# Second attention: the vector step in six groups instead of nine, heads' roots four tiles ahead

### What does this kernel compute?

```python
x = x + _L1_attn_ref(_layernorm(x, axis=-1), ...)
# inside, with h its normalised input:
q = split(h @ Wq.T + bq); k = split(h @ Wk.T + bk); v = split(h @ Wv.T + bv)
q = _apply_rope(_rmsnorm(q, norm_w), cos, sin)
k = _apply_rope(_rmsnorm(k, norm_w), cos, sin)
scores = jnp.einsum('bqhd,bkhd->bhqk', q, k)
pattern = jnp.square(scores / D_HEAD) * causal
z = jnp.einsum('bhqk,bkhd->bqhd', pattern, v).reshape(B, S, D_MODEL)
return h + z @ Wo.T * SCALE
```

### What was edited?

The heads' roots move one tile ahead, so that the scaling of a tile stands one step behind its Newton iteration and no longer in the same step. All work ahead of it moves a tile ahead too: additions of the experts, layer norms, projection, sums of squares and roots. The reciprocals of the heads get a slot for each of four tiles. With scaling, turning and addition in the first three groups, DVE's step needs six drains. The layer norm's reciprocal moves from the second group to the first. The pieces that were in the last four groups are put into two: up to the new state in one, the moments and the heads' reciprocals in the other. Counts in waits and the other engines' distances follow by one. One more turn of steps stands at the beginning.

The core of DVE's part of the diff:

```diff
-        hrec = sb("hrec", [P, 3, 2 * H])
+        hrec = sb("hrec", [P, 6, 2 * H])
...
                     stage(-1, add_attention)
-                    stage(3, newton_heads(0))
-                    stage(8, add_expert(0))
+                    stage(9, add_expert(0))
+                    stage(4, newton_heads(0))
+                    stage(3, scale_heads)
+                    inverse()
                     routes(stage, 0)
                     v.drain()
-                    stage(3, newton_heads(1))
-                    stage(8, add_expert(1))
-                    stage(2, product0a)
-                    inverse()
+                    stage(4, newton_heads(1))
+                    stage(9, add_expert(1))
+                    stage(3, turn)
+                    newton_both(0)
                     routes(stage, 1)
                     v.drain()
-                    stage(3, newton_heads(2))
-                    newton_both(0)
-                    stage(2, product0b)
+                    stage(4, newton_heads(2))
+                    stage(3, add_turned)
+                    newton_both(1)
+                    stage(2, product0a)
                     routes(stage, 2)
                     v.drain()
-                    stage(3, scale_heads)
-                    newton_both(1)
+                    newton_both(2)
+                    stage(2, product0b)
                     routes(stage, 3)
                     v.drain()
-                    stage(3, turn)
-                    newton_both(2)
                     routes(stage, 4)
-                    v.drain()
-                    stage(3, add_turned)
                     stage(-2, normalise2)
-                    stage(7, normalise1)
+                    stage(8, normalise1)
                     stage(2, products)
-                    v.drain()
-                    stage(4, sum_squares)
-                    stage(8, stats1)
+                    stage(5, sum_squares)
+                    stage(9, stats1)
                     stage(3, sum_k)
-                    v.drain()
                     stage(-1, stats2)
-                    stage(8, moments1)
                     stage(0, new_state)
                     v.drain()
+                    stage(9, moments1)
                     stage(-1, moments2)
-                    stage(4, inverse_heads)
+                    stage(5, inverse_heads)
                     v.drain()
```

And on the other engines:

```diff
-                    stage(9, load_got)
+                    stage(10, load_got)
...
-                        need(g, s("a1_ln1"), i, t + 7)
+                        need(g, s("a1_ln1"), i, t + 8)
...
-                    stage(4, root_heads)
+                    stage(5, root_heads)
...
-                    stage(6, copy_x1)
-                    stage(5, copy_qkv)
+                    stage(7, copy_x1)
+                    stage(6, copy_qkv)
...
-                        need(pe, s("a1_xT"), i, t + 5)
+                        need(pe, s("a1_xT"), i, t + 6)
...
-                    stage(6, flip_x1)
+                    stage(7, flip_x1)
...
-                    stage(5, qkv)
+                    stage(6, qkv)
```

More of the change, by code:

```diff
@@ L773, in roots @@
                     def roots():
-                        if not isinstance(i, int) or 0 <= T * i + r + 8 < TOKENS // P + 9:
-                            need(a, s("a1_mv"), i, r + 9)
+                        if not isinstance(i, int) or 0 <= T * i + r + 9 < TOKENS // P + 10:
+                            need(a, s("a1_mv"), i, r + 10)
                             need(a, s("a1_var2"), i, r)
@@ L857, in body @@
                 stream(i, step)
-            each_body(body)
+            each_body(body, -2)
             a.wait_ge(s("a1_idx2"), SEQS)
@@ L1167, in newton @@
             def newton(work, a_, eps, scale, k):
-                r, e1, e2 = work[:, 0], work[:, 1], work[:, 2]
+                r, e1, e2 = work
                 if k == 0:
@@ L1178, in step @@
                 def step(r, stage):
-                    layernorms = not isinstance(i, int) or 0 <= T * i + r + 7 < TOKENS // P + 9
+                    layernorms = not isinstance(i, int) or 0 <= T * i + r + 8 < TOKENS // P + 10
                     def row(i, t):
@@ L1199, in moments1 @@
                     def moments1(i, t):
-                        v.bn_aggr(moments[:, t % 2, 0, :], bn1[:, t % 2, :]).then_inc(s("a1_mv"), 1)
+                        v.bn_aggr(moments[:, (t + 1) % 2, 0, :], bn1[:, t % 2, :]).then_inc(s("a1_mv"), 1)
                     def inverse():
                         if layernorms:
-                            wait_earlier(v, s("a1_std"), T * i + r + 8)
+                            wait_earlier(v, s("a1_std"), T * i + r + 9)
                             v.reciprocal(recs[:, 0, :], stds[:, (r + 1) % 2, :])
@@ L1208, in newton_both @@
                         if layernorms:
-                            newton(recs, moments[:, (r + 1) % 2, :, 1], EPS, 1, k)
+                            newton((recs[:, 0], recs[:, 1], recs[:, 2]), moments[:, (r + 1) % 2, :, 1], EPS, 1, k)
                     def normalise1(i, t):
                         need(v, s("a1_res"), i, t - T + 1)
-                        v.tensor_scalar(xn[:, t, :], row(i, t), moments[:, t % 2, 0, 0:1], recs[:, 0, 0:1],
+                        v.tensor_scalar(xn[:, t, :], row(i, t), moments[:, (t + 1) % 2, 0, 0:1], recs[:, 0, 0:1],
                                         ALU.subtract, ALU.mult).then_inc(s("a1_ln1"), 1)
@@ L1223, in inverse_heads @@
                         need(v, s("a1_hstd"), i, t + 1)
-                        v.reciprocal(hrec[:, 0, :], hstd[:, t % 4, :])
+                        v.reciprocal(hrec[:, t % 4, :], hstd[:, t % 4, :])
                     def newton_heads(k):
-                        return lambda i, t: newton(hrec, hsum[:, t % 4, :], DH * 2.0 ** -23, DH, k)
+                        return lambda i, t: newton((hrec[:, t % 4, :], hrec[:, 4, :], hrec[:, 5, :]), hsum[:, t % 4, :],
+                                                   DH * 2.0 ** -23, DH, k)
                     def scale_heads(i, t):
                         v.tensor_tensor(heads_of(qk[:, t, :]), heads_of(qk[:, t, :]),
-                                        hrec[:, 0, :].unsqueeze(2).broadcast_to([P, 2 * H, DH]), ALU.mult)
+                                        hrec[:, t % 4, :].unsqueeze(2).broadcast_to([P, 2 * H, DH]), ALU.mult)
                     def turn(i, t):
@@ L1656, in qkv @@
                         need(pe, s("a1_qv"), i, t)
-                        wait_earlier(pe, s("a1_scopy"), min((T * i + t - 13) // T, SEQS))
+                        wait_earlier(pe, s("a1_scopy"), min((T * i + t - 14) // T, SEQS))
                         pe.matmul(banks[4][:, 0:3 * D], x1T[:, t, :], WA[1][:, 0:3 * D], start=True, stop=True)\
@@ L1680, in flip_x1 @@
                         need(pe, s("a1_xT"), i, t)
-                        need(pe, s("a1_sqr"), i, t - 4)
+                        need(pe, s("a1_sqr"), i, t - 5)
                         pe.transpose(banks[2][:, 0:P], xn[:, t, :], ident).then_inc(s("a1_t1"), 1)
@@ L1705, in sums @@
                     if t == T - 1:
-                        need(pe, s("a1_qv"), i, t + 13)
+                        need(pe, s("a1_qv"), i, t + 14)
                         routing_sums(banks[4], 3 * D, s("a1_mask2"), i, s("a1_sums"))
```

### What did one profiled run look like?

The page is one execution under the profiler, slowest core; times in us unless marked ns, Lnnn a source line. Parts: engine busy times, 40 slices in busy tenths (PEclk is TensorE's granted clock), DMA queues, the critical chain, the costliest instruction groups (busy, mean ns, idle before and its releaser), DMA issues.

```text
span 1473.5 us, 40659 instructions
## 1 busy us (share of the span) xinstructions
PE 1245.0 (84%) x13472; PEld 1018.1 (69%) x13472; DVE 945.1 (64%) x3875; ACT 749.6 (51%) x2287; POOL 709.1 (48%) x679
## 2 busy tenths in 40 slices
PE   2787787569999938898888988888699999999997
PEld 1565565458899816665655656566489999999986
DVE  6788887534555568888888889887442222222278
ACT  1344343212222338887887878887444444444443
POOL 1034465675666613334555565564652555555400
PEclk9889787699999959999999999999799999999999
DMA  4101111355666410111111111110255777777565
GB/s 137 28 25 35 34 43 41 104 154 160 194 183 185 137 43 15 30 28 36 44 46 44 42 45 46 42 39 28 60 125 155 228 229 231 226 230 224 156 195 166
DMA packets 147654, 155.19 MB, mean 105 GB/s; under 512 B 19719, under 2 KB 120337, under 8 KB 147496
## 3 DMA queue, kind: packets, MB, share of 16 engines
q1 hardware_dynamic: 130088, 119.30, 29.8%
q0 software_dynamic: 17408, 33.87, 6.8%
HBM read 108.47 MB, written 46.70 MB: 105 GB/s over the span
## 4 chain that ended last, share of the span: by engine, by line
PE 41%; DVE 33%; DVEq 10%; issue 8%; ACT 3%; DMA 2%; SPq 2%; POOL 1%; POOLq 0%; ACTq 0%
PE bank L1452 17%; PE bank L1464 14%; DVE WT L1258 2%; PE bank L1436 2%; DVE X L1192 2%; DVE hsum L1219 2%; DVE qk L1230 2%; DVEq L1322 2%; DVE X L1159 1%; PE bank L1501 1%; DVE scaled L1241 1%; DVE xn L967 1%; DVE turned L1238 1%; DVE qk L980 1%; DVE xn L1214 1%
## 5 line engine op out<-in xcount | busy, mean ns | idle before, releaser
L628 POOL DMA_INDIRECT ys<-YT,spot x288 | 283.1, 983 | 229.9 <-DVE YT L1065 151.0
L1452 PE MATMUL bank<-XC,WT 128*128 128x256 f32 x1152 | 277.6, 385 | 2.9 <-DVE XC L1098 2.9
L648 POOL TENSOR_SCALAR_AFFINE_SELECT score<-score 128x2048 f32<-128x2048 f32 x64 | 144.9, 2263 | 225.4 <-DVE xn L1214 167.2
L1452 PEld LDWEIGHTS bank<-XC,WT 128*128 128x128 f32 x1152 | 210.9, 193 | 27.2 <-DVE XC L1098 3.8
L616 POOL DMA_INDIRECT xs<-xn,idx x128 | 123.1, 962 | 173.3 <-DVE idx L357 134.5
L694 ACT ACTIVATE HT<-bank,WT 128x256 f32<-128x256 f32 x288 | 120.7, 470 | 148.0 <-PE bank L1452 146.2
L1065 DVE TENSOR_TENSOR YT<-bank,BT 128x256 f32<-128x256 f32 x144 | 60.5, 420 | 202.9 <-PE bank L1464 202.6
L692 ACT ACTIVATE SG<-bank,WT 128x256 f32<-128x256 f32 x144 | 60.4, 471 | 177.2 <-PE bank L1452 177.2
L1464 PEld LDWEIGHTS bank<-WT,HT 128*128 128x128 f32 x1152 | 139.9, 192 | 3.7
L662 POOL DMA_INDIRECT xs<-xn,idx x128 | 125.3, 979 | 34.0 <-issue 31.8
L1464 PE MATMUL bank<-WT,HT 128*128 128x128 f32 x1152 | 140.2, 275 | 0.0
(11 more groups left out here) (241 smaller groups left out, 2665.8 us busy)
## 6 DMA issues: line engine op xcount, KB each, us to landing
WT<-w_exp SPq DMA_DIRECT2D x72, 514.5 KB, 3.3
XT<-xs SPq DMA_DIRECT2D x144, 130.0 KB, 2.4
WT<-w_exp SPq DMA_DIRECT2D x72, 258.5 KB, 2.7
got<-ys SPq DMA_DIRECT2D x64, 128.0 KB, 2.8
BT<-b_out SPq DMA_DIRECT2D x73, 64.0 KB, 3.5
ys<-YT,spot POOLq DMA_INDIRECT x288
X<-x_in SPq DMA_DIRECT2D x8, 512.0 KB, 4.2
xs<-xn,idx POOLq DMA_INDIRECT x256, 2.4
```

The source lines that it names most:

```text
L628: g.indirect_dma_start(ys[n], bass.IndirectOffsetOnAxis(spot[m][:, a_:a_ + 1], 0), YT[m][:, a_, :], None, bounds_check=2 * TOKENS - 1, oob ...
L648: g.affine_select(out=all_scores, in_=all_scores, compare_op=ALU.is_ge, fill=0.0, base=0, pattern=[[0, H], [1, P]], channel_multiplier=-1)\
L1452: last = pe.matmul(hp[:, c, :], own[:, P * cc:P * (cc + 1)], XC[u], start=True, stop=True)
```

### How long did it take before?

| | us |
|---|---|
| median of three runs | 1472.29 |
| the profiled execution | 1475.28 |
| its span, first to last instruction | 1473.5 |
| DVE busy | 945.1 (64%) |
| PE busy | 1245.0 (84%) |
| ACT busy | 749.6 (51%) |
| POOL busy | 709.1 (48%) |

### What was expected?

DVE was taken to pace the second attention, plain steps only 0.07 us above the ring of PE and ACT. Waits 16.5, plain steps 1, clock 5.5 and ramp 0 gave 23 us back: 1449.5 us, from 1440 to 1466.

### Faster or slower?

The edit saved 1.6% of the run time.

The changed kernel took 1449.87 us, the median of four runs (1448.69 to 1455.73), where the kernel before took 1474.48 beside it (four runs, 1469.65 to 1478.29): a ratio of 0.9837, with a 95% interval from 0.9811 to 0.9862. Measured again later, beside the last experiments, it took 1455.27 (four runs, 1453.02 to 1458.03), where before took 1472.67: 0.9875 [0.9842, 0.9908]. The forecast was 1449.5, from 1440 to 1466. Its profiled execution took 1448.69 us with a span of 1446.6, against 1475.28 and 1473.5.

The account below looks back on a forecast made before the run.

Parts of the forecast that it names:

- Three drains fewer: DVE's step in the second attention: each drain removed worth 0.16 us, three 0.48, a plain step 7.44 to 6.96 us.
- Against the ring: Plain steps become bound at 7.37 us by PE and ACT waiting on each other in turn; DVE waits 0.4 us.
- Routing steps: Steps in which DVE also does routing: 8.18 to 7.70 us, with about 0.4 us of waiting left per sequence.
- The longest step: DVE's longest step with routing: 9.31 to 8.38 us, ACT's longest wait 2.03 to 1.2 us.
- Sum of the waits: ACT's waits for DVE's sums of squares: 1.6 us per routing sequence instead of 4.8; 16.5 of 26.1 us come back.
- The clock: TensorE's granted clock no longer falls to half after the longest steps: 5.5 us back, between 0 and 8.8.
- the clock still falls: Rival: TensorE's clock keeps falling after the longest steps, the 5.5 us do not come, 1455 us; chance 0.12.
- The ramp: One more step at the start of the second attention: cost at 0, between -1 and +2.8 us.
- The mask: POOL's mask beside DVE's step: room shrinks from 0.54 to 0.22 us, cost at 0; rival of collision 1490 us, chance 0.09.
- drains cost nothing: Rival: DVE's step stays 7.44 us and only the longer start is left, 1475 us; chance 0.05.

Follow-up runs that it names:

- a_nine: The changed kernel with three drains put back, new order kept: 1468.71 us, 0.9978 of the kernel before.
- b_eight: The kernel before with one drain fewer, the new state placed ahead of the first moments: 1460.66 us, 0.9929 of the kernel before.
- after_again: The changed kernel measured once more, unaltered, beside the last experiments: 1455.27 us.
- c_sums: The changed kernel with the four routing pieces that use the copied sums one group later: 1441.25 us, 0.9767 of the kernel before.
- c_again: The changed kernel with the routing sums' pieces one group later, measured again beside the changed kernel: 1440.40 us, 0.9778 of the kernel before.
- h_all: The changed kernel with routing sums a group later, POOL's mask also awaiting the second normalisation, and ACT's turned-rows copy ahead of the heads' roots: 1441.87 us.
- i_both: The changed kernel with the routing sums' pieces one group later and POOL's mask also waiting for DVE's second normalisation: 1442.47 us.
- b_sums: The kernel before with the routing sums' pieces one group later and nothing else: 1468.96 us, 0.9970 of the kernel before.
- e_late: The changed kernel with POOL's mask waiting for DVE's sum of squares of the same step instead of its normalisation: 1458.38 us in a single run.
- d_gate: The changed kernel with POOL's mask also waiting for DVE's second normalisation of the same step: 1448.46 us, 0.9815 of the kernel before.

### Why the prediction came out as it did

The total came out within 1 us of the forecast in the first measurement and 6 us above it in the second. Not all of its steps held.

- *Three drains fewer.* 6.96 us forecast, 6.98 measured. The 0.16 us for a drain held where work stands on both sides of it (0.19 and 0.16 in a_nine), not at an empty group, 0.04. So the three drains are worth 0.39 us and not 0.48; about the other 0.07 us of the step's 0.46 is the heads' first Newton operation, 0.18 us (802.92) instead of 0.26, as in b_eight. So the 0.02 us between forecast and step are partly luck.
- *Against the ring.* Held: behind the longest steps ACT's rounds are 7.36 to 7.37 us, and DVE waits for the roots, 18 and 6 times. On DVE it shows a little later than forecast: the first two plain steps of most sequences are 6.9 to 7.2 us, in which DVE takes its lead, and only then comes one of 7.36 to 7.37.
- *Routing steps.* 7.70 forecast; the second of them is 7.57 to 7.65, the first 7.9 to 8.2, of which 0.2 us is a wait for ACT.
- *The longest step.* 8.38 forecast, 8.49 to 8.72 measured in four of six, 9.02 and 9.87 in the others: this term was mis-sized. The order, with the two instructions in the first group, returned the 0.45 us estimated (a_nine), and the wait for the sums came out at 0.46 as said. The three drains returned 0.36 us there and not 0.48. The rest is that DVE now enters this step earlier, after one of 6.74 us instead of 7.24, and then waits for the sums on ACT's time; the held addition of 0.61 us lies in that wait too. What counts is ACT's wait: 1.28 to 1.40 in four of six, where 1.2 was forecast from 2.03 (the longest before was in fact 2.12, at 999.68).
- *Sum of the waits.* 9.6 us forecast, 11.2 measured. The two parts missed in opposite directions: the six longest steps have 10.1 us where 7.2 was forecast, 1.5 of it by the one held step (2.93 instead of 1.4), and all others together 1.1 where 2.4 was.
- *The clock.* 5.5 us for falls that would be gone. They are not gone, and this step of the prediction failed: before, five rounds after the longest steps took 8.39 to 8.77 us, 5.6 us over 7.43 in sum; after, two remained (8.47 and 8.53, 2.3 us over 7.37), in the profile of after_again four, 5.1 us. So the term was worth 3.3 us in one and 0.5 in the other. The rival "the clock still falls" (1455) describes the second measurement well, and c_sums shows what the step wanted: with waits of at most 1.07 us none of 24 rounds in four profiles (c_sums, c_again, h_all, i_both) fell.
- *The ramp.* Cost at 0, between -1 and +2.8. From the first addition of the experts to the first of the attention it took 39.7 us before and 41.8 after: 2.1 us slower, near the upper end. The kernels without the longer ramp had 39.6 and 39.9 (b_eight, b_sums), those with it and six drains 40.5 to 41.8, so it costs 0.6 to 2.2 us.
- *The mask.* Cost at 0 with 0.22 us of room. In plain steps that held, with 0.19 us: the mask of the step at 802.41 starts at 807.07, ends at 809.40, and the first addition of the experts comes at 809.59. Behind the shortest steps (6.74 us) it did not, but there DVE waits for the sums anyway. The case that the prediction did not look at is the gate that opens at the cap: 1.8 us of DVE in two steps of 64, of which the second costs nothing (i_both).

Of the profile's 26.6 us, 21.7 lie in the stage, of which the ramp gives back 2.1. The stage's part: 15.1 us from the waits (26.3 from 556 to 1009 us before, 11.2 after), 3.3 from the clock, about 1 from plain steps; some 2 us I can't assign. The other 7 us lie where the change does nothing: the first addition of the experts stood at 521.63 before and 516.97 after, and the profiles of all kernels here have it from 516.3 to 523.0 whatever they change; the part behind the stage ran from 418.7 to 424.0. That a forecast of 23 us met a profile difference of 26.6 and a median difference of 24.6 is therefore partly luck: in the stage itself the change brought 19.6 us net of the ramp, and 16.8 by the profile of after_again (470.6, the same ramp).

The rival that drains cost nothing fell with a_nine and b_eight. The Trainium skill, "VectorE: DVE Perf Modes", The DRAIN you can't avoid, has the next instruction start when the pipeline has emptied, but the same section adds that one which is not held starts earlier. The prediction drew on the first half alone; the rows agree with the second, as wherever no drain is written an instruction starts 0.09 us ahead of the end of the one before.

One reading of the rows was too narrow, without weight in the sum: the first instruction of the next step comes 0.14 us behind the end of the one before (825.48 against 825.02 + 0.32), not within 0.1.

What decides whether the clock falls after a wait of ACT of 1.17 to 2.03 us stays open: it fell after 1.17 (e_late) and not after 1.91 (before) or 2.03 (b_eight), and after 1.38 it did in one case and not in another.

### What carries over to other kernels?

Where one engine sets the pace by little, ask at once what the next bound is, and count each wait again against that: moving the sums' pieces was worth about 4 us while DVE set the pace and 11.5 of the stage when the ring did. Price a drain from the start times on either side of it, and only where there is work on both sides. When a pipeline is made a step deeper, look at its last steps too: counts that are capped at the end are reached one step earlier. And judge a forecast by its terms: here misses in the waits, the clock and the ramp, and scatter outside the stage, largely cancelled.

### Hardware behaviour that was not expected

- A mask on POOL holds a small Newton operation of DVE for its whole length, 1.98 us of 2.00, while a reduction, statistics and the new state ran beside such a mask in their usual 0.28 to 0.31 us (975.12 to 977.13 us in c_sums):

```profile
975.12 2.01 POOL L648 TENSOR_SCALAR_AFFINE_SELECT score<-score 128x2048 f32<-128x2048 f32 x1 [1.53 <-ACT score L798]
...
975.32 0.28 DVE L1250 TENSOR_REDUCE ksum<-qk 128x16 f32<-128x128 f32 x1
975.51 0.29 DVE L1289 BATCH_NORM_STATS2 bn<-X 128x6 f32<-128x128 f32 x1
```

- The granted clock after one and the same stall is 1.00 in one sequence and half in another, in one execution (d_gate) and between two of the same kernel (0 of 4 falls after waits of 1.28 to 1.40 us, then 2 of 4 after 1.16 to 1.39).
